# Four-layer transformer in f32: hand-overs between engines set apart in the order of work, the first group loaded sooner, and matmuls with weights of zero added

## The edit

- Each score group's maxima are combined right behind its last unit, and transposed two units later, where both stood together behind the second unit of the next group.
- Items of one chain (statistics, normalising, transposing, multiplying, storing) are put several steps apart instead of being spread evenly.
- The three stored rows of both q and k go out in 3 DMAs instead of 6; in the first layer the high and low parts alternate between two buffers; the first group's load waits for its own batch alone and stands ahead of the third chunk; VectorE normalises the first four chunks in place of GpSimd; the first x load is cut in two.
- `fill` adds four f32 matmuls with a 128 x 128 weight of zeros, accumulated into the sums, once in each of the 32 groups; `warm` issues two such matmuls in each of the two parts of the first two blocks of each attention, where `weigh` has nothing to do yet.

```diff
@@ scores_of
-    if unit % STEPS == STEPS - 1:
-        items.append(("maxima", unit // UNITS))
+    if unit % UNITS == UNITS - 1:
+        items.append(("combine", unit // UNITS))
@@ attention
         if blk >= WEIGH_LAG + base * BLOCKS:
             items.append(("weigh", blk - WEIGH_LAG, part))
+            if part and (blk - WEIGH_LAG) % BLOCKS == FILL_AT:
+                items.append(("fill", blk - WEIGH_LAG))
+        else:
+            items.append(("warm", blk, part))
@@ make_plan
-    for c in range(4):
-        plan += normed(0, c) + projected(0, c)
-        if c == 1:
-            plan += [("load", n) for n in range(SLOTS)] + [("wsplit",)]
-    rest = [item for c in range(4, CHUNKS) for item in normed(0, c) + projected(0, c)]
-    side = spread(rest, 0, A_LEAD - 4)
+    for c in range(2):
+        plan += projected_a(c)
+    plan += [("load", 0)]
+    rest = [("load", 1)]
+    for c in range(2, CHUNKS):
+        rest += projected_a(c)
+        rest += {2: [("load", 2)], 3: [("load", 3), ("wsplit",)]}.get(c, [])
+    side = spread(rest, 1, A_LEAD - 4)
@@ sync_program, store
+        for r in (slice(0, 4, 3), slice(1, 6, 4)):
+            sp.dma_start(rows[r].rearrange("k p s -> p k s"), high).then_inc(s.stored[h], DMA)
+        sp.wait_ge(s.low, n + 1)
+        sp.dma_start(rows[2:5:2].rearrange("k p s -> p k s"), low).then_inc(s.stored[h], DMA)
@@ tensor_program
+    def warm(blk, part):
+        pe.wait_ge(s.acc_cleared, 1)
+        if blk >= BLOCKS:
+            pe.wait_ge(s.acc_copied, blk // NT)
+        for t in range(2):
+            pe.matmul(m.acc[:, t * P:(t + 1) * P], m.zeros[:, :], m.ident[:, :], start=True, stop=True,
+                      skip_group_check=True)
+
+    def fill():
+
+        for t in range(CT):
+            pe.matmul(m.acc[:, t * P:(t + 1) * P], m.zeros[:, :], m.ident[:, :], start=False, stop=False,
+                      skip_group_check=True)
```

More of the change, by code:

```diff
@@ L53 @@
 SUMS_AT = 6
+FILL_AT = 3
 A_LEAD = 44
@@ L58 @@
 LOADS = 2 * GH
+STORES = 3
 ONE, TWO = "one bank", "two banks"
@@ L110, in spread, with staged, projected_a, projected_b @@
     return out
[L113 to L126, removed]
+def staged(at, *stages):
+    out = {}
+    for later, item in stages:
+        out.setdefault(at + later, []).append(item)
+    return out
+def projected_a(c):
+    return [("stats", 0, c), ("apply", 0, c), ("turn", 0, c), ("qk", 0, c, 0),
+            ("v", 0, c), ("store", 0, c)]
+def projected_b(c, at, pace):
+    stages = (("stats", 2, c), ("apply", 2, c), None, ("turn", 2, c), ("qk", 2, c, 0), ("qk", 2, c, 1),
+              ("rotate", 2, c), ("v", 2, c), ("high", 2, c), ("low", 2, c), ("store", 2, c))
+    return staged(at, *((int(k * pace), item) for k, item in enumerate(stages) if item))
+def prepared(layer, c, at, pace):
+    stages = (("stats", layer, c), ("apply", layer, c), None, None, ("turn", layer, c), None, ("logits", layer, c))
+    return staged(at, *((int(k * pace), item) for k, item in enumerate(stages) if item))
+def mixed_heads(c, at):
+    return staged(at, (0, ("oturn", c)), (3, ("omix", c)))
 def scores_of(unit):
@@ L148, in attention @@
         at.setdefault(step, []).append(unit)
+    add_side(side, {max(at) + 1: [("maxima", base + GROUPS - 1)]})
     items = []
@@ L200, in make_plan @@
     plan = []
-    for c in range(4):
-        plan += normed(0, c) + projected(0, c)
-        if c == 1:
-            plan += [("load", n) for n in range(SLOTS)] + [("wsplit",)]
-    rest = [item for c in range(4, CHUNKS) for item in normed(0, c) + projected(0, c)]
-    side = spread(rest, 0, A_LEAD - 4)
+    for c in range(2):
[6 more added lines that the diff above has]
+    side = spread(rest, 1, A_LEAD - 4)
     for unit in range(A_LEAD):
         plan += scores_of(unit) + side.get(unit, [])
-    side = {}
+    side = {60: [("bweights",)]}
     for b in range(2):
         for h in range(HALVES):
-            add_side(side, spread(prepared(1, b * HALVES + h), (b + 1) * NG * UNITS + SUMS_AT + 4 + 8 * h,
-                                  (b + 1) * NG * UNITS + SUMS_AT + 12 + 8 * h))
-    add_side(side, {STEPS - 30: [("chain", 1, 0)], STEPS - 20: [("chain", 1, 1)], 60: [("bweights",)]})
+            add_side(side, prepared(1, b * HALVES + h, (b + 1) * NG * UNITS + SUMS_AT + 5 + 4 * h, 2))
+    add_side(side, {STEPS - 30: [("chain", 1, 0)], STEPS - 20: [("chain", 1, 1)]})
     plan += attention(0, A_LEAD, 1.0, side)
@@ L221, in make_plan @@
         for h in range(HALVES):
-            add_side(side, spread(prepared(1, b * HALVES + h), at + 1 + 4 * h, at + 5 + 4 * h))
-        add_side(side, {at + 11: [("chain", 1, b)]})
+            add_side(side, prepared(1, b * HALVES + h, at + 1 + 4 * h, 0.7))
+        add_side(side, {at + 12: [("chain", 1, b)]})
     late = []
     for c in range(CHUNKS):
-        work = normed(2, c) + projected(2, c)
         at = (c + 1) * NE + 1
-        if at + 6 < LAYER_UNITS:
-            add_side(side, spread(work, at, at + 6))
+        if at + 9 < LAYER_UNITS:
+            add_side(side, projected_b(c, at, 0.8))
         else:
-            late += work
+            late.append(c)
         if c == 1:
-            add_side(side, {at + 7: [("load", GROUPS + n) for n in range(SLOTS)]})
+            add_side(side, {at + 9: [("load", GROUPS + n) for n in range(SLOTS)]})
     begin = 2 * NE + 14
@@ L238, in make_plan @@
     plan += feed_forward(1, side)
-    side = spread(late, 2, 42)
+    side = {}
+    for i, c in enumerate(late):
+        add_side(side, projected_b(c, 4 + 20 * i, 2))
     for b in range(B - 1):
[L242 to L247, removed]
+        begin = (b + 1) * NG * UNITS + SUMS_AT + 4
+        for h in range(HALVES):
+            add_side(side, mixed_heads(b * HALVES + h, begin + 2 * h))
+            if b < 2:
+                add_side(side, prepared(3, b * HALVES + h, begin + 10 + 4 * h, 2))
     add_side(side, {STEPS - 30: [("chain", 3, 0)], STEPS - 20: [("chain", 3, 1)]})
@@ L251, in make_plan @@
     side = {}
-    add_side(side, spread([item for h in range(HALVES) for item in (("oturn", 6 + h), ("omix", 6 + h))], 2, 8))
+    for h in range(HALVES):
+        add_side(side, mixed_heads(6 + h, 2 + h))
     for b in range(2, B):
@@ L255, in make_plan @@
         for h in range(HALVES):
-            add_side(side, spread(prepared(3, b * HALVES + h), at + 1 + 4 * h, at + 5 + 4 * h))
-        add_side(side, {at + 11: [("chain", 3, b)]})
+            add_side(side, prepared(3, b * HALVES + h, at + 1 + 4 * h, 0.7))
+        add_side(side, {at + 12: [("chain", 3, b)]})
     plan += feed_forward(3, side)
@@ L312, in allocate @@
     m.ident = sb("ident", [P, P])
+    m.zeros = sb("zeros", [P, P])
     m.w_q = sb("w_q", [P, 2, 2, D])
@@ L375, in sem @@
         return ctx.enter_context(nc.semaphore(name))
+    s.x_first = [sem(f"x_first{h}") for h in range(HALVES)]
     s.x_loaded = [sem(f"x_loaded{b}") for b in range(B)]
@@ L385, in signals @@
     s.x_low, s.product, s.rotated, s.high, s.low = (sem(k) for k in ("x_low", "product", "rotated", "high", "low"))
-    s.stored = sem("stored")
+    s.stored = [sem(f"stored{h}") for h in range(HALVES)]
     s.group_loaded = [sem(f"group_loaded{slot}") for slot in range(SLOTS)]
@@ L405, in chunk_cols, with limb_slot, early @@
     return slice(c * CHUNK, (c + 1) * CHUNK)
+def limb_slot(m, layer, c):
+    if layer == 0 and c % 2:
+        return tuple(buf[:, :].bitcast(F32R) for buf in (m.prod_c, m.prod_s))
+    return m.limbs[:, 0, :], m.limbs[:, 1, :]
 def half_slot(c):
     return c // HALVES % 2, slice(c % HALVES * CHUNK, (c % HALVES + 1) * CHUNK)
+def early(layer, c):
+    return layer == 0 and c < 4
 def ffn_unit(k):
@@ L423, in x_load @@
                          a["x"][b, :, :].rearrange("(t p) d -> p t d", p=P)).then_inc(s.x_loaded[b], DMA)
-        x_load(0)
+        for h in range(HALVES):
+            sp.dma_start(m.x[:, chunk_cols(h)].rearrange("p (t d) -> p t d", d=D),
+                         a["x"][0, h * CHUNK:(h + 1) * CHUNK, :].rearrange("(t p) d -> p t d", p=P)
+                         ).then_inc(s.x_first[h], DMA)
         for dst, src in ((m.w_q[:, 0, 0, :], a["a_wq"]), (m.w_q[:, 1, 0, :], a["a_wk"]), (m.w_v[:, :], a["a_wv"])):
@@ L451, in store @@
         n = counts.nth("store", layer, c)
[L452 to L458, removed]
+        rows = m.qk_rows[b].rearrange("c r p s -> (c r) p s")[:, :, h * CHUNK:(h + 1) * CHUNK].bitcast(F32)
+        high, low = (limb.bitcast(F32).rearrange("p (c s) -> p c s", c=2) for limb in limb_slot(m, layer, c))
+        sp.wait_ge(s.high, n + 1)
+        for r in (slice(0, 4, 3), slice(1, 6, 4)):
+            sp.dma_start(rows[r].rearrange("k p s -> p k s"), high).then_inc(s.stored[h], DMA)
+        sp.wait_ge(s.low, n + 1)
+        sp.dma_start(rows[2:5:2].rearrange("k p s -> p k s"), low).then_inc(s.stored[h], DMA)
     def load(n):
         layer, b, g = group_of(n)
```

(61 more changed lines are left out.)

## What the kernel has to compute

```python
x = x + attn_a(layernorm(x), Wq, Wk, Wv)      # 16 heads of 8; softmax first, causal mask after it
x = x + ffn(layernorm(x), ...)                # 8 experts, top 2, and one shared expert
x = x + attn_b(layernorm(x), ...)             # 16 heads of 8, rotary q and k, no mask, w_out and bias
x = x + ffn(layernorm(x), ...)
...
scores = einsum('bhsd,bhtd->bhst', q, k) * SCALE
attn = softmax(scores, axis=-1)
out = einsum('bhst,bhtd->bhsd', attn, v)
...
y_e = (silu(x @ w1[e]) * (x @ w3[e])) @ w2[e] # gated by the router's two top scores
```

## Baseline

| | us |
|---|---|
| median of 3 runs (2555.61 to 2615.72) | 2564.66 |
| the profiled execution: its own time, and its span | 2579.61, 2577.6 |
| TensorE busy, share of the span | 2289.0, 89% |
| VectorE busy | 1475.0, 57% |
| ScalarE busy | 1453.3, 56% |
| GpSimd busy | 614.6, 24% |
| mean granted TensorE clock, share of full speed | 0.712 |

### Profiler output for the unedited kernel

How to read it: one execution, slowest core, us unless ns; L and a number is a source line. 1 busy time by engine, 2 the same in 40 slices (tenths; PEclk the granted TensorE clock), 3 DMA queues, 4 the chain that set the end, 5 groups by cost and what they waited for, 6 DMA issues and landing times.

```text
span 2577.6 us, 42007 instructions
## 1 busy us (share of the span) xinstructions
PE 2289.0 (89%) x16704; PEld 1014.5 (39%) x16704; DVE 1475.0 (57%) x1761; ACT 1453.3 (56%) x3012; POOL 614.6 (24%) x618
## 2 busy tenths in 40 slices
PE   3379999999999998786889999999999999999888
PEld 2133333333333336654552222332233223325777
DVE  1478786886877822466675555555565555622333
ACT  1127775775776775433345555655565556657656
POOL 4121223233222215744441000010001000001554
PEclk7558786886877879887886555655565556659989
DMA  4310100000000000110010100000000000000000
GB/s 144 117 50 14 37 25 14 15 25 15 15 15 14 2 2 26 52 47 25 25 50 1 38 14 14 14 13 14 13 14 14 13 14 14 2 1 2 13 9 13
DMA packets 38834, 61.75 MB, mean 24 GB/s; under 512 B 5104, under 2 KB 20080, under 8 KB 38512
## 3 DMA queue, kind: packets, MB, share of 16 engines
q1 hardware_dynamic: 38640, 59.08, 6.4%
HBM read 30.74 MB, written 27.26 MB: 23 GB/s over the span
## 4 chain that ended last, share of the span: by engine, by line
PE 74%; DVE 13%; POOL 5%; issue 4%; ACT 2%; SPq 1%; DMA 1%; POOLq 0%; DVEq 0%; ACTq 0%
PE ps_sum L1046 29%; PE ps_two L1002 18%; DVE negmax L838 10%; PE ps_one L1025 6%; PE ps_two L1066 3%; PE ps_sum L1025 3%; PE ps_one L1084 3%; POOL xn L551 3%; PE ps_two L980 2%; PE ps_one L1066 2%; PE ps_two L1015 2%; PE ps_sum L1084 1%; PE ps_sum L1066 1%; POOL x L605 1%; SPq L468 1%
## 5 line engine op out<-in xcount | busy, mean ns | idle before, releaser
L838 DVE TENSOR_REDUCE negmax<-ps_two 128x2 f32<-128x1024 f32 x1024 | 1223.1, 1223 | 571.9 <-PE ps_two L1002 568.3
L700 ACT ACTIVATE probs<-ps_one 128x512 f32<-128x512 f32 x1359 | 769.5, 595 | 390.6 <-PE ps_one L1025 194.6
L1002 PE MATMUL ps_two<-kx,qx 24*128 24x512 f32 x2048 | 653.8, 656 | 81.3 <-DVE negmax L838 44.2
L1046 PE MATMUL ps_sum<-probs,vg 128*9 128x256 f32 (+1 forms) x6144 | 690.0, 536 | 6.9 <-ACT sums L707 5.6
L1025 PE MATMUL ps_one<-qx,kx 26*128 26x512 f32 x1359 | 671.1, 640 | 4.5 <-ACT probs L700 4.5
L700 ACT ACTIVATE probs<-ps_sum 128x512 f32<-128x512 f32 x689 | 410.2, 595 | 191.2 <-PE ps_one L1025 169.4
L1002 PEld LDWEIGHTS ps_two<-kx,qx 24*128 24x128 f32 x2048 | 238.7, 237 | 673.5 <-issue 363.0
L1025 PE MATMUL ps_sum<-qx,kx 26*128 26x512 f32 x689 | 441.8, 641 | 0.0
L605 POOL TENSOR_TENSOR x<-x,scaled 128x512 f32<-128x512 f32 x152 | 194.4, 1279 | 482.6 <-ACT scaled L741 310.7
L1025 PEld LDWEIGHTS ps_one<-qx,kx 26*128 26x128 f32 x1359 | 267.0, 248 | 87.6 <-ACT probs L700 60.1
L588 POOL TENSOR_TENSOR pdiag<-probs,causal 128x512 f32<-128x512 f32 x128 | 163.7, 1279 | 351.9 <-ACT probs L700 332.1
(11 more groups left out here) (121 smaller groups left out, 1634.3 us busy)
## 6 DMA issues: line engine op xcount, KB each, us to landing
qk_rows<-limbs SPq DMA_DIRECT2D x96, 256.0 KB, 2.8
qx<-qk_rows SPq DMA_DIRECT2D x128, 96.0 KB
kx<-qk_rows SPq DMA_DIRECT2D x128, 96.0 KB
qx<-mlimbs SPq DMA_DIRECT2D x256, 4.0 KB
x<-in_x SPq DMA_DIRECT2D x4, 512.0 KB, 6.4
out_dram<-x SPq DMA_DIRECT2D x8, 256.0 KB, 2.3
probs<-in_w SPq DMA_DIRECT2D x2, 512.0 KB, 5.8
attn<-in_rope SPq DMA_DIRECT2D x1, 1024.0 KB, 5.1
```

What stands on the lines that cost most here:

```text
L700: act.activation(m.probs[:, blk % PROB_SLOTS, EXP_HEADS[k], :], bank, ACT.Exp, scale=SCALE).then_inc(s.freed[ONE], 1)
L838: dve.tensor_reduce(m.negmax[:, unit // UNITS % 2, half, first:first + NT + 1:NT], ps.rearrange("p (h k) -> p h k", h=2), AX.X, ALU.max, n ...
L1002: last = pe.matmul(slot[:, bank * CHUNK:(bank + 1) * CHUNK], m.qx[rows, n % SLOTS, i * P:(i + 1) * P], m.kx[rows, n % SLOTS, half * CHUNK: ...
L1046: last = pe.matmul(m.acc[32 * h:32 * h + width, q0 - half * CHUNK:q1 - half * CHUNK], w, src, start=j == 0 and part == 0 and k == 0, stop= ...
```

## Forecast, written ahead of the run

TensorE at half clock in the second attention was taken as the bound. Savings of some 190 us there, 40 in the first attention, 50 at the start and nothing for spacing made 280: 2285 us, between 2180 and 2430.

## On the chip

The edit saved 14.9% of the run time.

The changed kernel takes 2219.1 us (median of four runs, 2176.38 to 2260.74) against 2590.19 us for the kernel before (four runs, 2555.61 to 2641.07), 371 us less. Most kernels here have shorter executions (within 1.5% of the fastest) and longer ones at a lower granted clock; between the shorter ones the changed kernel takes 2178.0 us (clock 0.89) against 2560.1 us, a ratio of 0.8507 (95% interval 0.8437 to 0.8578), while the profile shown is of a longer one (2260.74 us, clock 0.84).

A forecast was written before the change was run, and what follows sets the result against it.

The forecast's parts named there:

- What bounds the kernel: Second attention, some 960 us: TensorE, busy without a gap at half its clock nearly throughout, bounds where the added matmuls act.
- The matmuls of zeros, priced at 190 us: Second attention: four zero matmuls per group and the removed maxima wait save 17 us in 13 groups, some 190 net.
- The first attention, counted at 40 us: First attention: 32 maxima set a 39 us floor under groups of about 47; waiting TensorE loses its clock; 40 us saved.
- The start, counted at 50 us: At the start: the 28.25 us wait for the stores goes, and some of the later chunk waits; 50 us saved.
- The spacing of the side items, counted at nothing: Mixture layers: putting the items several steps apart saves nothing.
- The strongest way to the other side: Zero weights do not lift TensorE's clock; fills and warm cost up to 75 us; about 2590 us; within 2%: 0.06.

## Looking back

### Why the prediction was right, and which of its terms were wrong

**The main cause.** The kernel runs 371 us shorter mainly because TensorE is granted its full clock for longer, and the cause of this that the runs show is one wait that is gone. At the start of each of the 32 groups TensorE used to stand idle 1.4 to 3.1 us (52.3 us in all) until VectorE had combined the last group's maxima. In the first attention 13 of these starts met the full clock, and behind every one of them it fell within 4 us from full to half, 2.4 to 1.2 GHz: eight weighing matmuls went from 0.62 to 1.04 us. With that wait alone put back into the changed kernel it took 2417.7 us instead of 2219.1, 199 us more, of which the waits themselves are 36. With six matmuls of zeros put into the same wait, so that TensorE worked through it, the time was 2167.6 us, and in the first attention all 13 group starts that met the full clock kept it. So idle time at that place takes the clock, not the lateness of the hand-over.

**The other parts.** A part's price depends on what else is there. The wait that is worth 199 us in the changed kernel is worth 106 in the kernel before, where the early combination alone brought the time from 2569.0 to 2462.7 us. The new start and order of the items weigh nearly as much, and no run tries them by themselves: with the early combination and no zeros they bring 2462.7 to 2287.8 us (175 us, on two chips; 128 between the two profiles), with the late combination and zeros 2493.3 to 2417.7 (76 us). The zeros, last, take off 69.

**What bounds the kernel.** Right: the attentions run at TensorE's clock. Between the profiles the clock rose from 0.77 to 0.93 in the first and from 0.58 to 0.76 in the second, while the other engines' busy times hardly moved, and 254 of the 318.6 us between these two executions lie there.

**The matmuls of zeros, priced at 190 us.** The mechanism is real and the size was wrong. It was taken from one place where four full f32 matmuls lifted the clock, as if each fill would, and all of it was put into the second attention. Without the zeros the changed kernel took 2287.8 us, so they give 69, and 53 of the 159 us by which the second attention is shorter. In the profiled execution all 16 fills of the first attention met a clock that was already full, and of the eight in the second that met half the clock four were followed by the full clock; with twice as many matmuls in each it was five of five. The prediction credited the zeros with what the removed wait and the new order did: it named the wait as what ends a lift, but priced the pair as one term.

**The first attention, counted at 40 us.** Too small by more than half: it measured 95 us. The step that failed was the thought that TensorE, once held back by VectorE's maxima, would lose its clock again in waiting for VectorE. Most groups now follow each other in 41.3 us (44 on average) where they took 50 on average, close to the 39 us that the maxima alone need, and the clock mostly stays full through it: waits of 0.44 to 0.48 us at the hand-overs left it full in ten of twelve groups. The early combination alone, put into the kernel before, brought this stage from 797 to 716 us.

**The start, counted at 50 us.** Wrong: 14 us. The wait of 28 us for the stores did go, but a wait of 18 us for the first group's load stands there now, and the last four chunks still follow each other in 17 to 20 us, where the last three took 21 to 22.

**The spacing of the side items, counted at nothing.** Wrong on the low side, and without a reason given. The two mixture stages are 37 and 13 us shorter. The first of them took 329 us without the zeros and 366 us in the old order with the early combination, so the new order makes that gain, not the zeros. The same two profiles differ by another 58 us in the second attention (960 to 902 us, clock 0.61 to 0.67), and there it stays open which item's place does it.

**The total.** The too small terms (first attention, spacing, and the removed wait in the second attention, which had no price of its own) and the too large ones (zeros, start) nearly cancel. That is luck, and it is why the forecast gain of 280 us came near the 318.6 us of the profiles (371 in the medians).

**The strongest way to the other side** was that weights of zero do not lift the clock, as the eight transposes of a group's sums do not. Weights of zero do: fills that began at half the clock were followed by the full clock four times in eight in the changed kernel, and seven times in twelve where they were added alone to the kernel before, which saved 106 us in the median and 40 between the shorter executions. The transposes were misread too: already in the trace of the kernel before, 4 of the 14 sets that began at half the clock in the second attention were followed by the full clock within 4 us (those at 1497.57, 1562.43, 1956.54 and 2324.33 us).

What the Trainium skill says bears on two of these points. Its page "TensorE: Matmul & The Clock Gate", section "A second HAM failure mode: psum-queue depth-cycling", tells of a kernel in which short idle times between groups of matmuls make the clock go back and forth; this case's trace agrees, with 1.42 us of idle time ahead of the fall from 0.62 to 1.04 us. The same page, in "What's actually happening", says that activity releases the throttle; here the measurement decides otherwise: in a stretch of 145 us TensorE was busy for 144.76 us, and the granted clock was 0.50 throughout.

Still open: how much of the gap between the executions near 2178 us and near 2260 us is the luck of the fills (only the longer kind was profiled), why the first attention lost its clock more often with the longer fills, and what in the new order of the items helps the second attention.

### What to carry to other kernels

When TensorE is busy all the time and the granted clock is near half, look for the short idle time just ahead of each fall: 36 us of waits cost 199 us here. Not every fall has one; of those left in the second attention, the two at 1492.62 and 1693.57 us had no idle time of 0.2 us or more just ahead of them. Move the work that TensorE waits for to right behind its own last input, away from its reader, or let TensorE do full-width f32 matmuls that change nothing while it waits. Test such parts one at a time, and the order of the work as one of them, since they share one clock and a part's price depends on which others are there.

### What the runs showed of the hardware that was not expected

A busy TensorE is not a TensorE at full clock: 855 matmul instructions in 145 us, nearly without a gap, all ran at half the clock, although two fills of zeros stood among them. Idle times of 0.44 to 0.48 us at a group's start left the full clock alone in ten of twelve cases in the changed kernel's first attention, and those of 1.42 to 1.87 us ended it in 13 of 13 in the kernel before; the run with the wait put back has one case that kept it through 1.43 us, at 1565.79 us. Four full f32 matmuls (2.08 us at half the clock) were followed by the full clock in 21 of 33 cases over four kernels, eight (3.78 us and less, since the clock rises within them) in five of five; in four of the 21 and one of the five other full-width matmuls stood between. Zero weights are enough for it. The eight transposes of a group's sums (1.97 us), which had seemed to do nothing, were followed by the full clock in two of the seven cases at half the clock in the changed kernel, at 1838.54 and 2017.98 us.
